# Inverse norms of q and k by a power on GpSimd, and another order of the work in attention

## The edit

The sums of squares are only guarded from below (no factor of -0.5), and GpSimd raises them to the power -0.5. The keys are scaled with it on VectorE. The queries are not scaled: the inverse norm of q enters the softmax as the scale of the exponential, and the negated row maximum is multiplied with it. The lists of steps of ScalarE, VectorE and GpSimd are in another order, low parts of splits move from the attention to the layer norm's place, and the 12 matmuls during the layer norm become 4, 3 and 2, the second and third lot behind waits.

```diff
--- before.py
+++ after.py
@@ -23,7 +23,7 @@
 
 
-WARM = 12
+WARM_LN = (4, 3, 2)
 WARM_A = (10, 2)
 WARM_START = (8, 6)
@@ -47,9 +47,10 @@
     "h0": [(18, 0), (18, 1)], "g1": [(19, 0)], "h1": [(19, 1), (20, 0)], "g2": [(20, 1)], "h2": [(21, 0), (21, 1)],
     "down": [(22, 0), (22, 1)]}
-SPLIT_LO = {"x": [(5, 0), (5, 1), (5, 2), (5, 3)], "max0": [(8, 0), (8, 1)], "max1": [(8, 2), (8, 3), (9, 0)],
-    "div1": [(9, 1), (9, 2)], "p1": [(9, 3), (10, 0), (10, 1)], "wo": [(10, 2), (10, 3), (11, 0), (11, 1), (11, 2), (11, 3),
-    (12, 0), (12, 1)], "ln": [(12, 2), (12, 3), (13, 0), (13, 1), (13, 2), (13, 3)], "g0": [(17, 0), (17, 1)],
+SPLIT_LO = {"x": [(5, 0), (5, 1), (5, 2), (5, 3)], "max0": [(8, 0), (8, 1)], "div1": [(8, 2)],
+    "p1": [(8, 3), (9, 0), (9, 1), (9, 2), (9, 3), (10, 0), (10, 1)], "wo": [(10, 2), (10, 3), (11, 0)],
+    "ln": [(11, 1), (11, 2), (11, 3), (12, 0), (12, 1), (12, 2), (12, 3), (13, 0), (13, 1), (13, 2), (13, 3)],
+    "g0": [(17, 0), (17, 1)],
     "h0": [(17, 2), (17, 3)], "g1": [(18, 0), (18, 1)], "h1": [(18, 2), (18, 3), (19, 0)], "g2": [(19, 1)],
     "h2": [(19, 2), (19, 3), (20, 0), (20, 1)], "down": [(20, 2), (20, 3), (21, 0), (21, 1), (21, 2), (21, 3)]}
@@ -952,21 +953,19 @@
 FFN_PE = (("gate", 0), ("value", 0), ("gate", 1), ("turn", 0), ("value", 1), ("gate", 2), ("turn", 1), ("value", 2),
     ("out", 0), ("turn", 2), ("out", 1), ("out", 2))
-ATTENTION_ACT = (("rows", 0), ("split", "rot0"), ("norms", 0), ("rows", 1), ("split", "rot1"),
-    ("norms", 1), ("split", "rot3"), ("rows", 2), ("rows", 3), ("norms", 2),
-    ("keys", 0), ("split", "v0"), ("norms", 3), ("values", 0), ("split", "exp01"), ("exp", 0, 0),
-    ("keys", 1), ("exp", 0, 1), ("probs", 0), ("exp", 1, 0), ("values", 1),
-    ("exp", 1, 1), ("split", "v1"), ("mix", 0, 0), ("mix", 0, 1), ("probs", 1), ("split", "p1"), ("mix", 1, 0), ("split", "wo"))
-ATTENTION_DVE = (("sums", 0), ("halve", 0), ("straight", 0), ("newton1", 0), ("straight", 1),
-    ("sums", 1), ("newton2", 0), ("halve", 1), ("rotate", 0), ("rotate", 1), ("newton1", 1), ("newton3", 0),
-    ("newton2", 1), ("newton3", 1), ("scale", 0), ("sums", 2), ("halve", 2), ("queries", 0), ("straight", 2),
-    ("sums", 3), ("newton1", 2), ("rotate", 2), ("newton2", 2), ("halve", 3), ("straight", 3),
-    ("max", 0, 0), ("newton1", 3), ("newton3", 2), ("newton2", 3), ("negate", 0, 0), ("newton3", 3), ("rotate", 3),
-    ("scale", 1), ("max", 0, 1), ("negate", 0, 1), ("invert", 0, 0), ("divide", 0, 0), ("queries", 1), ("split", "max0"),
+ATTENTION_ACT = (("rows", 0), ("split", "rot0"), ("rows", 1), ("split", "rot1"),
+    ("split", "rot3"), ("rows", 2), ("rows", 3), ("keys", 0), ("split", "v0"), ("values", 0), ("split", "exp01"), ("exp", 0, 0),
+    ("values", 1), ("keys", 1), ("exp", 0, 1), ("probs", 0), ("exp", 1, 0),
+    ("exp", 1, 1), ("mix", 0, 0), ("mix", 0, 1), ("split", "v1"), ("probs", 1), ("split", "p1"), ("mix", 1, 0), ("split", "wo"))
+ATTENTION_DVE = (("sums", 0), ("guard", 0), ("straight", 0), ("straight", 1),
+    ("sums", 1), ("guard", 1), ("rotate", 0), ("rotate", 1), ("keys", 0), ("sums", 2), ("guard", 2), ("queries", 0), ("straight", 2),
+    ("sums", 3), ("rotate", 2), ("guard", 3), ("straight", 3),
+    ("max", 0, 0), ("negate", 0, 0), ("keys", 1), ("rotate", 3),
+    ("max", 0, 1), ("negate", 0, 1), ("invert", 0, 0), ("divide", 0, 0), ("queries", 1), ("split", "max0"),
     ("max", 1, 0), ("negate", 1, 0), ("invert", 0, 1), ("divide", 0, 1),
-    ("max", 1, 1), ("negate", 1, 1), ("probs", 0), ("split", "max1"), ("invert", 1, 0), ("divide", 1, 0),
+    ("max", 1, 1), ("negate", 1, 1), ("probs", 0), ("invert", 1, 0), ("divide", 1, 0),
     ("invert", 1, 1), ("divide", 1, 1), ("split", "div1"), ("probs", 1), ("split", "p1"), ("mix", 1, 1), ("split", "wo"))
-ATTENTION_POOL = (("sines", 0), ("sines", 1), ("keys", 0), ("sines", 2), ("sines", 3), ("keys", 1))
+ATTENTION_POOL = (("sines", 0), ("norms", 0), ("sines", 1), ("norms", 1), ("sines", 2), ("norms", 2), ("sines", 3), ("norms", 3))
 
 CHUNKS = [("qkv", 1, 0), ("qkv", 0, 0), ("qkv", 1, 1), ("qkv", 0, 1), ("qkv", 2, 0), ("qkv", 2, 1), ("wo", 0), ("wo", 1)]
...
@@ -1201,14 +1197,6 @@
 
         return rows[:].rearrange("p (h s n) -> p h s n", h=2, s=2)[:, :, 0]
-
-    def scale_queries(eng, ops, l, a):
-
-        r = 2 * a + 1
-        eng.wait_ge(rotated.sem, rotated.at(l, r + 1))
-        eng.wait_ge(newton_done.sem, newton_done.at(l, r + 1))
-        rows = qrow[:, a].rearrange("p (h d) -> p h d", h=HALF)
-        ops.tensor_tensor(rows, rows, rnorm[:, r].unsqueeze(2).to_broadcast([P, HALF, DH]), ALU.mult).then_inc(q_scaled[a].sem, 1)
 
     def run(steps, do):
...
@@ -1325,16 +1313,6 @@
                 nc.scalar.activation(sq[:, r % 2], out_of(name)[:], ACT.Square).then_inc(squared.sem, 1)
 
-            def inverse_norms(r):
-
-                act.wait_ge(halves_ready.sem, halves_ready.at(l, r + 1))
-                nc.scalar.activation(lnbuf[:, r % 2], ss[:, r], ACT.Ln,
-                                     scale=-2.0 * LN_SHIFT).then_inc(logs_ready.sem, 1)
-                act.wait_ge(logs_ready.sem, logs_ready.at(l, r + 1))
-                after(act, negmax_ready, l, 0)
-                nc.scalar.activation(rnorm[:, r], lnbuf[:, r % 2], ACT.Exp, bias=half_log[:, 0:1],
-                                     scale=-0.5).then_inc(rnorm_ready.sem, 1)
-
             def keys_by_column(a):
 
@@ -1353,6 +1331,7 @@
                 for h in range(4 * g, 4 * g + 4):
                     ins = nc.scalar.activation(prob[:, a, h], score[:, h], ACT.Exp, bias=negmax[:, a, h:h + 1],
+                                               scale=rnorm[:, 2 * a + 1, h:h + 1],
                                                accum_out=psums[:, a, h:h + 1])
                 ins.then_inc(probs_ready.sem, 1)
...
@@ -1439,16 +1418,16 @@
                                     ALU.mult).then_inc(sines.sem, 1)
 
-        def scaled_keys(l, a):
-            r = 2 * a
-            pool.wait_ge(rotated.sem, rotated.at(l, r + 1))
-            pool.wait_ge(newton_done.sem, newton_done.at(l, r + 1))
-            rows = krow[:, a].rearrange("p (h d) -> p h d", h=HALF)
-            nc.gpsimd.tensor_tensor(rows, rows, rnorm[:, r].unsqueeze(2).to_broadcast([P, HALF, DH]),
-                                    ALU.mult).then_inc(k_scaled.sem, 1)
+        def inverse_norms(l, r):
+
+            if l == 0 and r == 0:
+                pool.wait_ge(power_ready.sem, 1)
+            pool.wait_ge(guarded.sem, guarded.at(l, r + 1))
+            after(pool, negmax_ready, l, 0)
+            nc.gpsimd.tensor_tensor(rnorm[:, r], ss[:, r], power[:], ALU.pow).then_inc(norms_ready.sem, 1)
 
         def layer(l):
-            run(ATTENTION_POOL, {"sines": lambda r: turned_part(l, r), "keys": lambda a: scaled_keys(l, a)})
+            run(ATTENTION_POOL, {"sines": lambda r: turned_part(l, r), "norms": lambda r: inverse_norms(l, r)})
             if l + 1 < DEPTH:
                 tables(l + 1)
...
@@ -1494,18 +1473,24 @@
                                         ALU.mult).then_inc(cosines.sem, 1)
 
-            def scaled_queries(a):
-                scale_queries(dve, nc.vector, l, a)
+            def scaled_keys(a):
+
+                r = 2 * a
+                dve.wait_ge(rotated.sem, rotated.at(l, r + 1))
+                dve.wait_ge(norms_ready.sem, norms_ready.at(l, r + 1))
+                rows = krow[:, a].rearrange("p (h d) -> p h d", h=HALF)
+                nc.vector.tensor_tensor(rows, rows, rnorm[:, r].unsqueeze(2).to_broadcast([P, HALF, DH]),
+                                        ALU.mult).then_inc(k_scaled.sem, 1)
 
             def sums(r):
...
                                         ALU.add).then_inc(sums_ready.sem, 1)
 
-            def halves(r):
+            def guard(r):
 
                 dve.wait_ge(sums_ready.sem, sums_ready.at(l, r + 1))
-                nc.vector.tensor_scalar(ss[:, r], ss[:, r], 1e-24, -0.5, ALU.max, ALU.mult).then_inc(halves_ready.sem, 1)
+                nc.vector.tensor_scalar(ss[:, r], ss[:, r], 1e-24, None, ALU.max).then_inc(guarded.sem, 1)
 
             def rotation(r):
@@ -1518,19 +1503,6 @@
 
 
-            def newton_1(r):
-                dve.wait_ge(rnorm_ready.sem, rnorm_ready.at(l, r + 1))
-                nc.vector.tensor_tensor(step_tmp[:, r], rnorm[:, r], rnorm[:, r], ALU.mult).then_inc(newton_square.sem, 1)
-
-            def newton_2(r):
-                dve.wait_ge(newton_square.sem, newton_square.at(l, r + 1))
-                nc.vector.tensor_tensor(step_tmp[:, r], step_tmp[:, r], ss[:, r], ALU.mult).then_inc(newton_factor.sem, 1)
-
-            def newton_3(r):
-                dve.wait_ge(newton_factor.sem, newton_factor.at(l, r + 1))
-                nc.vector.scalar_tensor_tensor(out=rnorm[:, r], in0=step_tmp[:, r], scalar=1.5, in1=rnorm[:, r], op0=ALU.add,
-                                               op1=ALU.mult).then_inc(newton_done.sem, 1)
-
             def largest(a, g):
```

(30 more changed lines are left out.)

## What the kernel has to compute

```python
def l2norm(t):
    return t / jnp.maximum(jnp.linalg.norm(t, axis=-1, keepdims=True), 1e-12)

def attn_layer(x, Wqkv, qs, ksc, Wo):
    q, k, v = jnp.split(x @ Wqkv, 3, -1)          # then 16 heads of 64
    q = l2norm(q) * qs
    k = l2norm(k) * ksc
    q = q * cos * scale + rotate_half(q) * sin * scale
    k = k * cos * inv + rotate_half(k) * sin * inv
    sim = jnp.einsum('bhwie,bhwje->bhwij', q, k) * 8.0
    attn = softmax(where(mask, -max, sim))
    return (attn @ v).reshape(b, n, 1024) @ Wo

for i in range(6):
    x = attn_layer(shift_tokens(x), Wqkv[i], ...) + x
    x = ffn_layer(x, ln_g[i], ln_b[i], W1[i], ...) + x   # layer norm, gated GELU
```

## Baseline

| | before |
|---|---|
| median of 3 runs | 673.33 us (667.3 to 677.09) |
| the profiled execution, its own time | 671.82 us |
| its span (slowest core) | 669.7 us |
| spans of the eight cores | 655.3 to 669.7 us |
| mean granted TensorE clock of the slowest core | 0.957 |
| busy: TensorE (PE) | 586.3 us, 88% |
| busy: VectorE (DVE) | 464.7 us, 69% |
| busy: ScalarE (ACT) | 368.8 us, 55% |
| busy: GpSimd (POOL) | 82.3 us, 12% |
| DMA | 128.00 MB, mean 191 GB/s |
| chain that ended last | PE 35%, DVE 21%, DMA 11%, issue 4%, ACT 1% |

### Its profile

The page is one execution under the profiler, slowest core; times in us unless marked ns, Lnnn a source line. Parts: engine busy times, 40 slices in busy tenths (PEclk is TensorE's granted clock), DMA queues, the critical chain, the costliest instruction groups (busy, mean ns, idle before and its releaser), DMA issues.

```text
span 669.7 us, 9541 instructions; the slowest of 8 cores (655.3 to 669.7 us)
## 1 busy us (share of the span) xinstructions
PE 586.3 (88%) x3389; PEld 451.7 (67%) x3389; DVE 464.7 (69%) x930; ACT 368.8 (55%) x818; POOL 82.3 (12%) x79
## 2 busy tenths in 40 slices
PE   8999888998888789788898789977899878997878
PEld 4787655766666559666596558865588655876657
DVE  3756775865649775587858976679666887758760
ACT  3423685874447646466465836467364674556611
POOL 0100000005443000230004100031000400022000
PEclk8999898999989899978999989989899898998899
DMA  7416999957839347993499946896379944996000
GB/s 212 120 33 134 220 227 237 272 190 249 242 72 301 134 131 174 307 297 117 153 238 314 283 131 200 209 294 212 126 210 279 304 131 136 211 327 208 1 0 8
DMA packets 71835, 128.00 MB, mean 191 GB/s; under 512 B 7527, under 2 KB 20905, under 8 KB 70350
## 3 DMA queue, kind: packets, MB, share of 16 engines
q1 hardware_dynamic: 71790, 127.41, 67.0%
HBM read 113.89 MB, written 0.13 MB: 170 GB/s over the span
## 4 chain that ended last, share of the span: by engine, by line
PE 35%; DVE 21%; DMA 11%; issue 4%; ACT 1%; DVEq 0%; ACTq 0%
PE proj L1718 6%; PE proj L1719 6%; PE proj L1726 6%; DMA ring_raw<-in_L_ffn_W_dram 5%; PE proj L1705 3%; PE score L1705 3%; DVE ring_raw_as L1193 3%; DMA more<-in_L_ffn_W_dram 3%; DMA late<-in_L_ffn_W_dram 3%; DVE prob L1552 2%; DVE rowmax L1537 2%; DVE qkv_rows L1211 2%; DVE late_lo L1193 2%; PE proj L1687 2%; PE score L1813 2%
## 5 line engine op out<-in xcount | busy, mean ns | idle before, releaser
L1718 PE MATMUL proj<-ring_hi,xt 128*128 128x512 f32 (+1 forms) x288 | 115.2, 401 | 1.4 <-ACT xt L1308 0.5
L1193 DVE TENSOR_TENSOR ring_raw_as<-ring_raw,ring_hi 128x512 fp32r<-128x512 f32 (+1 forms) x152 | 88.9, 647 | 0.0
L1726 PE MATMUL proj<-ring_hi,xt 128*128 128x512 f32 (+1 forms) x288 | 76.1, 383 | 0.0
L1437 POOL TENSOR_TENSOR turned_half<-straight,cur_tab 128x512 f32<-128x512 f32 x24 | 37.4, 1569 | 312.4 <-ACT straight L1324 312.4
L1188 ACT CAST ring_hi<-ring_raw 128x1024 fp32r<-128x1024 f32 (+1 forms) x76 | 72.2, 991 | 6.0 <-DMA ring_raw<-in_L_ffn_W_dram 5.9
L1719 PE MATMUL proj<-ring_raw_as,xt 128*128 128x512 f32 (+1 forms) x176 | 68.2, 388 | 0.0
L1718 PEld LDWEIGHTS proj<-ring_hi,xt 128*128 128x128 f32 x288 | 56.0, 194 | 16.5 <-issue 4.0
L1726 PEld LDWEIGHTS proj<-ring_hi,xt 128*128 128x128 f32 x288 | 53.3, 191 | 9.3
L614 DVE TENSOR_REDUCE chunkmax<-score_a 128x1 f32<-128x512 f32 x64 | 43.4, 687 | 16.8 <-PE score_a L788 16.7
L1193 DVE TENSOR_TENSOR late_lo<-late,ring_hi 128x512 fp32r<-128x512 f32 (+1 forms) x88 | 53.0, 660 | 0.0
L494 ACT ACTIVATE prob_a<-score_a,rowmax_a 128x512 f32<-128x512 f32 x64 | 43.7, 692 | 12.2 <-DVE rowmax_a L618 12.2
(11 more groups left out here) (251 smaller groups left out, 1266.0 us busy)
## 6 DMA issues: line engine op xcount, KB each, us to landing
ring_raw<-in_L_ffn_Wqkv_dram SPq DMA_DIRECT2D x24, 1024.0 KB, 7.6
ring_raw<-in_L_ffn_W_dram SPq DMA_DIRECT2D x18, 1024.0 KB, 17.6
late<-in_L_ffn_W_dram SPq DMA_DIRECT2D x12, 1024.0 KB, 15.8
late<-in_L_ffn_Wqkv_dram SPq DMA_DIRECT2D x10, 1024.0 KB, 7.7
ring_raw<-in_L_ffn_Wo_dram SPq DMA_DIRECT2D x6, 1024.0 KB, 12.1
ring_raw<-in_L_ffn_W_dram SPq DMA_DIRECT2D x8, 684.0 KB, 15.0
late<-in_L_ffn_Wo_dram SPq DMA_DIRECT2D x5, 1024.0 KB, 16.8
ring_raw_as<-ring_hi SPq DMA_DIRECT2D x16, 256.0 KB, 8.3
```

Of the source, the lines that this page charges most:

```text
L1193: nc.vector.tensor_tensor(piece(lo, g, t), piece(raw, g, t), piece(hi, g, t).bitcast(F32), ALU.subtract).then_inc(lo_ready.sem, 1)
L1437: nc.gpsimd.tensor_tensor(turned_half[:, r % 2].rearrange("p (h d) -> p h d", h=HALF), straight[:, r % 2].rearrange("p (h d) -> p h d", h= ...
L1718: nc.tensor.matmul(dst, high(t)[r], hi[high_slot(g)][r, t, cols], start=first and t == 0, stop=False)
L1726: ins = nc.tensor.matmul(dst, low(t)[r], hi[high_slot(g)][r, t, cols], start=False, stop=last and t == count - 1)
```

## Timing with the edit

Change in run time: -6.5%.

The changed kernel takes 627.13 us (median of 4 runs, 626.04 to 639.05) against 675.21 us before (median of 4). The ratio is 0.935, with a 95% interval of 0.925 to 0.945: faster by 6.5%.

The account below looks back on a forecast made before the run. In attention TensorE was taken to wait for VectorE or ScalarE operands. Savings of 6.3 us a layer (38 us in six), less 1.5 us a layer given back, left 29 us: 644 us predicted, range 622 to 670.

Parts of the forecast that it names:

- the first turning: First turning of q and k in each layer: 2.0 us saved of TensorE's 3.2 us wait for the scaled queries.
- the terms for the splits: Attention, per layer: 1.2 us from splits ahead of the last softmax, 1.5 us from those ahead of the residual sum.
- what was given back: Weight loads: weights per layer stay the same, so 1.5 us a layer of the savings was given back.
- two splits ahead of the last softmax: Ahead of the last softmax: two splits leave the chain, saving 1.2 us a layer.
- the five ahead of the residual sum: Eight splits of 4.46 us there: three stay, four go in before the last mix; 1.5 us saved a layer.
- the clock-keeping matmuls: Nine instead of twelve, tied to the normalization: 0.5 us saved a layer of their 4.28 us.
- The terms for the norms: Per layer: 2.0 us at the first turning, 1.1 us for the second pair's Newton step and scaling.
- the two operations that I said were drawn out: Ahead of the first turning: last Newton operation, 1.06 us, and query scaling, 1.65 us, drawn out while GpSimd scales keys.
- The second term: The second pair's Newton step and scaling on VectorE: 1.1 us saved a layer, sized by the 1.06 us row.
- The rival that did not happen: GpSimd power of some 8 us delays both turnings, about 700 us; slower by over 2% had chance 0.10.
- my 1 us: Price taken for one power of 128x8 on GpSimd: about 1 us, nearest row a 128x512 multiply at 1,569 ns.

## Looking back

### Why it came out faster than forecast

The kernel was forecast at 644 us, 29 us faster, and took 627, faster by 46 (673.33 less 627.13). The direction held, and so did the mechanism that savings come from waits of TensorE for VectorE. Of the terms of the sum only one, the first turning (the transposing of q and k on TensorE), came out near its size.

**Main cause.** The moved low splits of the weights, more than the norms. With the new places of the splits and the new lots of matmuls alone the six layers were 30.7 us shorter, with the norms and orders alone 15.9, with the whole change 44.1. One lot of twelve matmuls in the changed kernel cost nothing (429.0 us against 430.0), so the 30.7 us are the splits. Moving just five of them from ahead of the residual sum to the layer norm's place gave 13.5 us: the stretch from the second group's values to the layer norm's turning fell from 11.27 to 8.78 us a layer. With all the splits moved, and so three gone from between the two groups' probabilities, that stretch fell from 7.91 to 6.10 us; the five alone had left it at 7.91.

**The step that failed: the terms for the splits, and what was given back.** I had put 1.2 us a layer for two splits ahead of the last softmax, 1.5 for the five ahead of the residual sum, and 0.5 for the clock-keeping matmuls, 3.2 in all; the runs show 1.8, 2.5 and 0. Ahead of the last softmax stood three splits of 0.6 us, not two. Against the five I had charged four that now stand ahead of the last mix, which took 1.3 us off; but the stretch is 8.78 us with the four and 8.78 us without them, in the run that moved the five alone. The twelve matmuls took 4.28 us because the clock was low; at full clock they take 2.75. The splits gave 5.1 us a layer in all (30.7 over 6); the remaining 0.8 came in stretches whose operands they do not bring earlier, where I take it to be the clock, which was not tried apart. And I gave back 1.5 us a layer, 9 us, to weights that arrive late. The feed-forward stretch stayed at 27.5 us and little of that is to be seen: ScalarE's longest kind of wait for weights went from 5.9 us in six layers on core 0 before to 8.4 us on core 6 after, and all that TensorE waits ahead of the first turning there is 3.8 us, in two layers.

**The terms for the norms.** I had 2.0 us for the first turning and 1.1 us for the second pair's Newton step and scaling, 3.1 a layer; measured alone the norms and orders gave 2.65 (15.9 over 6). The first term came out near: the stretch ahead of the first turning fell by 2.5 us, 15.63 to 13.12. One reading behind it was wrong: of the two operations that I said were drawn out while GpSimd scales the keys, only the Newton operation was; the 1.65 us scaling of the queries ran beside the next sine product (from 365.01 us, the product from 364.84). The second term had no wait behind it. TensorE went into the second turning without standing still, before and after, and from there to the second group's probabilities it took 9.49 us before and 9.73 with the norms alone. The first group's probabilities were turned 0.7 us sooner, but the second group's scores then waited for ScalarE's exponentials of the first. Besides the first turning the norms gave some 0.7 us between the two turnings of q and k; filling TensorE's waits and nothing else gave 0.56 there, so most of it is clock.

The 1.1 and 0.5 us that bought nothing and the 1.5 us that did not come back nearly cancel in the sum. That the forecast is no further off is in this part luck.

The forecast had no price for the scale operand: one exponential went from 376 to 458 ns, and leaving the scale out made the changed kernel's layers 5.2 us shorter in all, 4.0 us of it between the first group's probabilities and the second group's values. The Trainium skill, "ScalarE: Activation LUTs", section "What ACT_TABLE_LOAD costs", says that each per-partition pointer operand adds about 93 ns to an activation; by that, 96 of them in the changed kernel make an estimated 8.9 us of ScalarE. The traces agree: 82 ns against before, 91 ns against the run without it.

**A term that was missing: the clock.** Before, TensorE sat 1.7 to 6.1 us ahead of each first turning, 1.96 us ahead of the second group's probabilities and 1.93 us ahead of the shift, and its granted clock fell to the lower of its two levels, 1.2 GHz, behind many of these gaps; over the six layers it was 0.95 on the slowest core, after the change 0.99 on core 6. Filling the three gaps with seven matmuls each, and nothing else, gave 12.0 us of the six layers back. The Trainium skill, "TensorE: Matmul & The Clock Gate", section "Part 1: The HAM clock gate (the "warmup" mystery)", sets the array's clock by how busy it has been, at one of two levels; the rows agree, 0.85 in the stretch with the 1.93 us gap and 1.00 in the same stretch without it. Not every gap did it: with the norms alone that stretch held the same gap, took 10.78 us in the fifth layer on core 0, and stayed at 1.00. The clock is no third part beside splits and norms: it is part of what both gave, and why shorter waits can be worth more than their length.

**The rival that did not happen.** A power of 8 us would have delayed both turnings. It took 1.85 us, nearly twice my 1 us, and stands ahead of the next sine product; in the fifth layer on core 6 that product ended at 492.93 us and its rotation began at 493.55. So about 0.6 us were left there; by that, a power longer by more than this would have held the rotation up; it was not tried.

### What to carry to other kernels

Before sizing an arithmetic saving, read what stands in the same engine's list between the last operand and the next thing that the busiest engine waits for: work that is due later (here a weight split, 0.6 us each) costs nearly its full length there (five of them 2.5 us a layer) and little where the engine has room (at most 0.4 us more in the feed-forward). Before a term is put on a wait, see that the engine stands still there: ahead of the second turning it did not, and the 1.1 us bought nothing. A wait that lets the matrix engine's clock fall costs more than its length; fill the waits once with dummy matmuls to see how much of them is clock. And when a vector scaling is folded into an activation as a per-partition operand, count that operand per activation.

### What the runs showed of the hardware

The power on GpSimd took 1.85 us for 128x8 elements, more than the 1.38 us of a product of 128x512, which has 64 times as many. The 1.85 us is a mean: the power took 1.64 us where it began beside a copy on VectorE and 2.01 us where it began beside a product there.

GpSimd's sine product holds VectorE up, but the power does not. On core 2 of the changed kernel an addition of the rotation that takes 0.41 us otherwise took 1.55 us when it began beside a product, while two that ran beside a power kept 0.41 us. Over all eight cores the 23 additions that began beside a product alone took 1.36 to 1.53 us, the 143 that lie inside a power 0.41 or 0.42:

```profile
338.13 1.74 POOL L1427 TENSOR_TENSOR rnorm<-ss,power 128x8 f32<-128x8 f32 x1
...
338.64 0.41 DVE L1502 TENSOR_TENSOR qkv_rows<-qkv_rows,turned_half 128x256 f32<-128x256 f32 x1
338.98 0.41 DVE L1503 TENSOR_TENSOR qkv_rows<-qkv_rows,turned_half 128x256 f32<-128x256 f32 x1
...
342.85 1.30 POOL L1416 TENSOR_TENSOR turned_half<-straight,cur_tab 128x512 f32<-128x512 f32 x1
342.88 1.55 DVE L1502 TENSOR_TENSOR qkv_rows<-qkv_rows,turned_half 128x256 f32<-128x256 f32 x1
```

The Trainium skill, "SBUF — State Buffer", section "SBUF: two separate sides", says that GpSimd shares a pair of ports with VectorE instructions of two operands in SBUF as an exclusive lock, held for the whole instruction. The product agrees (1.55 us is 1.14 us over the addition's own time). For the power the measurement differs and decides: VectorE's additions with two operands ran beside it at their own pace.
